# Another order of the head's work, and two exchanged branch arms, in a two-layer GraphSAGE kernel with residual and LayerNorm

### What is the reference?

```python
def sage_conv(x, edge_index, Wl, bl, Wr):
    src, dst = (edge_index[0], edge_index[1])
    msg = x[src]
    agg = jax.ops.segment_sum(msg, dst, num_segments=N_NODES)
    cnt = jax.ops.segment_sum(jnp.ones((edge_index.shape[1],), x.dtype), dst, num_segments=N_NODES)
    agg = agg / jnp.maximum(cnt, 1.0)[:, None]
    return agg @ Wl.T + bl + x @ Wr.T
h = sage_conv(x, edge_index, W1l, b1l, W1r)
h = jax.nn.relu(h)
out = sage_conv(h, edge_index, W2l, b2l, W2r)
return _layernorm(x + out, axis=-1)
```

### What was edited?

The plan of the head is another one: the count of the later panes (C 1) goes behind the first product, and the pieces M, P, D, O and J go later among the transposes and products. VectorE's order follows: the second `find_rows` comes after the first two maxima, one more table is made ahead of the flag, and behind it tables and low parts take turns. The test of the flag is turned round on all five engines, so that the usual path's code stands directly behind it and the general path's in the other arm. The output stage, which stood once behind both arms, becomes a function `finish` that each arm calls, so its code is there twice; on SyncE the last store and the final waits stay behind the arms.

```diff
@@ -358,7 +358,7 @@
 
         def first_plan():
 
-            plan = [("C", 0), ("C", 1), ("T", 0), ("T", 1), ("X", (0, 0)), ("X", (0, 1)), ("U", (0, 0)), ("U", (0, 1)),
+            plan = [("C", 0), ("T", 0), ("T", 1), ("X", (0, 0)), ("X", (0, 1)), ("U", (0, 0)), ("C", 1), ("U", (0, 1)),
                     ("R", 0), ("U", (0, 2)), ("U", (0, 3)), ("W", 0), ("W", 1), ("G", 0)]
             made = 2
             rest = []
@@ -367,8 +367,8 @@
                 if s == 1:
                     rest += [("T", 2), ("T", 3)]
             rest += [("T", k) for k in range(4, WBANKS)]
-            after = {5: [("M", 0)], 7: [("P", 0)], 9: [("D", 0), ("S", 0)], 10: [("O", 0)], 12: [("J", 0), ("S", 1)],
-                     14: [("S", 2)], 16: [("S", 3)], 18: [("S", 4)], len(rest) - 1: [("R", 1)]}
+            after = {8: [("M", 0)], 10: [("P", 0)], 11: [("S", 0)], 12: [("D", 0)], 13: [("O", 0), ("S", 1)],
+                     15: [("J", 0), ("S", 2)], 17: [("S", 3)], 19: [("S", 4)], len(rest) - 1: [("R", 1)]}
             for i, piece in enumerate(rest):
                 plan.append(piece)
@@ -529,9 +529,49 @@
                 load_z(0)
                 load_z(1)
 
+            def store_out(q):
+                s, n = ORDER[q]
+                a = node_of(s, n)
+                sp.wait_ge(normed, q + 1)
+                sprayed(y[:, q % TPS, :], out[a:a + T, :], out_stored[q % TPS], True)
+
...
-            with sp.If(slow > 0):
+            with sp.If(slow < 1):
+                load_xs(0)
+                store_weights()
+                sp.wait_ge(window_stored, WPS)
+                spill(0)
+                for s in range(NG):
+                    step(s, True)
+                finish()
+            with sp.Else():
                 store_weights()
                 sp.wait_ge(all_padded, 2)
                 edges(dst_all, dst, E, all_in)
...
-                if q + TPS < ST:
-                    sp.wait_ge(out_stored[q % TPS], 32 * (q // TPS + 1))
-                    load_res(q + TPS)
+                finish()
+
+            store_out(ST - 1)
             for n in range(TPS):
                 sp.wait_ge(out_stored[n], 32 * len(range(n, ST, TPS)))
 
...
-            with pool.If(slow > 0):
-                G.memset(dst_all, FAR).then_inc(all_padded, 1)
-                G.memset(src_all, 0).then_inc(all_padded, 1)
-                for s in range(NG):
-                    add_b2(s, False)
-            with pool.Else():
+            with pool.If(slow < 1):
                 gather(2)
                 for s in range(NG):
                     if s + 3 < NG:
                         gather(s + 3)
                     add_b2(s, True)
-
+            with pool.Else():
+                G.memset(dst_all, FAR).then_inc(all_padded, 1)
+                G.memset(src_all, 0).then_inc(all_padded, 1)
+                for s in range(NG):
+                    add_b2(s, False)
 
         @block.vector
@@ -869,9 +877,9 @@
             then(V.tensor_tensor(disorder, dst_i, dst_next, ALU.is_gt))
             then(V.tensor_reduce(odd, disorder, AX.X, ALU.add))
             find_edges(0, 1, near_in[0], 1)
-            find_rows(1, NG, 2)
             max_piece(0)
             max_piece(1)
+            find_rows(1, NG, 2)
             dve.wait_ge(tables_ready, 3)
             join_rows(0)
             take_slots(0)
@@ -887,30 +895,99 @@
             find_scale(0)
             hot_batch(0, 6)
             take_scale(0)
+            hot_batch(0, 7)
             dve.wait_ge(ends_summed, 1)
             then(V.tensor_tensor(pane_edges[0:GS, :], bank[DEG][0:GS, AT_END:AT_END + NG], first_edge[0:GS, 0:NG],
                                  ALU.subtract))
             then(V.tensor_scalar(pane_over[0:GS, :], pane_edges[0:GS, :], float(CAP), None, ALU.is_gt))
             then(V.tensor_reduce(pane_most[0:GS, :], pane_over[0:GS, :], AX.X, ALU.max))
             V.tensor_tensor(odd[0:GS, :], odd[0:GS, :], pane_most[0:GS, :], ALU.add).then_inc(odd_ready, 1)
-            hot_batch(0, 7)
+            hot_batch(0, 8)
             dve.wait_ge(odd_summed, 1)
             V.tensor_copy(flag, bank[DEG][0:1, AT_ODD:AT_ODD + 1]).then_inc(flag_ready, 1)
 
             def finish_first():
-                hot_batch(0, 8)
                 join_rows(1)
-                for i in range(9, batches_in(0)):
-                    hot_batch(0, i)
                 for c in range(NSPLIT):
+                    if 9 + c < batches_in(0):
+                        hot_batch(0, 9 + c)
+                    if c == 4:
+                        take_slots(1)
                     dve.wait_ge(high_ready, c + 1)
                     low_part(x_in[0:T, c * XC:(c + 1) * XC, :], c * XC, XC, 0)
-                    if c == 1:
-                        take_slots(1)
+
...
             dve.wait_ge(flag_ready, 1)
             slow = dve.value_load(flag[0:1, 0:1])
-            with dve.If(slow > 0):
+            with dve.If(slow < 1):
+                finish_first()
+                for s in range(NG):
+                    step(s, True)
+                finish()
+            with dve.Else():
...
```

More of the change, by code:

```diff
@@ L530, in prefetch_z, with finish, load_res @@
                 load_z(1)
+            def store_out(q):
[3 more added lines that the diff above has]
+                sprayed(y[:, q % TPS, :], out[a:a + T, :], out_stored[q % TPS], True)
+            def finish():
+                sp.wait_ge(z_stored[0], 32 * (NFULL * TPS // 2 + 1))
+                for c in range(2, NSPLIT):
+                    sp.wait_ge(low_ready, NSPLIT + c)
+                    load_z(c)
+                    if c == 2:
+                        sp.wait_ge(r_added, ST)
+                        for s, n in LATER:
+                            sprayed(xs_of(s)[:, n, :], r_dram[:, s * TPS + n, :], r_stored, True)
+                sp.wait_ge(zr_summed, NFULL * TPS + 1)
+                sp.dma_start(counts[:, 0:2 * STRIP].rearrange("p (s c) -> p s c", s=2),
+                             early_dram.rearrange("s p c -> p s c")).then_inc(early_back, 16)
+                def load_res(q):
+                    s, n = ORDER[q]
+                    sprayed(y[:, q % TPS, :], r_dram[:, s * TPS + n, :], res_in[q % TPS])
+                sp.wait_ge(r_stored, 32 * (NFULL + len(LATER)))
+                for q in range(TPS):
+                    load_res(q)
+                for q in range(ST - 1):
+                    store_out(q)
+                    if q + TPS < ST:
+                        sp.wait_ge(out_stored[q % TPS], 32 * (q // TPS + 1))
+                        load_res(q + TPS)
             sp.wait_ge(flag_ready, 1)
             slow = sp.value_load(flag[0:1, 0:1])
-            with sp.If(slow > 0):
+            with sp.If(slow < 1):
[7 more added lines that the diff above has]
+            with sp.Else():
                 store_weights()
@@ L900, in finish_first, with finish, join, aggregate_stats @@
             def finish_first():
-                hot_batch(0, 8)
                 join_rows(1)
-                for i in range(9, batches_in(0)):
-                    hot_batch(0, i)
                 for c in range(NSPLIT):
+                    if 9 + c < batches_in(0):
+                        hot_batch(0, 9 + c)
+                    if c == 4:
+                        take_slots(1)
                     dve.wait_ge(high_ready, c + 1)
                     low_part(x_in[0:T, c * XC:(c + 1) * XC, :], c * XC, XC, 0)
-                    if c == 1:
-                        take_slots(1)
+            def finish():
+                dve.wait_ge(r_added, NOW)
+                dve.wait_ge(zmax_taken, len(LATER))
+                V.tensor_reduce(amax[:, 1:2], zmax, AX.X, ALU.max).then_inc(zmax_ready, 1)
+                find_scale(1)
+                take_scale(1)
+                dve.wait_ge(high_ready, NSPLIT + 1)
+                low_part(z_in[0][0:T, 0:1, :], 0, 1, 1)
+                for c in range(NSPLIT):
+                    dve.wait_ge(high_ready, NSPLIT + c + 2)
+                    if c == 0:
+                        low_part(z_in[0][0:T, 1:XC, :], 1, XC - 1, 1)
+                        for i, (s, n) in enumerate(LATER):
+                            dve.wait_ge(later_summed, i + 1)
+                            here = xs_of(s)[0:T, n, :]
+                            V.tensor_tensor(here, bank[LATER_BANK[i]][0:T, 0:D], here, ALU.add).then_inc(r_added, 1)
+                    else:
+                        low_part(z_in[c % 2][0:T, :, :], c * XC, XC, 1)
+                dve.wait_ge(unscale_ready, 2)
+                V.tensor_scalar(udegree, rdegree, scale[:, 3:4], None, ALU.mult).then_inc(udegree_ready, 1)
+                dve.wait_ge(udegree_ready, 1)
+                def join(q):
+                    s, n = ORDER[q]
+                    row, b = y[0:T, q % TPS, :], bank[q % 8]
+                    per_node = udegree[0:T, s * TPS + n:s * TPS + n + 1]
+                    dve.wait_ge(out_summed, q + 1)
```

(141 more changed lines are left out.)

### What does the profiler show before the change?

One profiled execution on the slowest core, in us unless ns is written; L12 is line 12 of the kernel. 1 busy time (PEld: TensorE's weight loads), 2 busy tenths in 40 slices (PEclk: granted clock), 3 DMA queues, 4 the chain that ended last, 5 costly groups with the idle time before them and its releaser, 6 DMA issues.

```text
span 545.4 us, 6743 instructions
## 1 busy us (share of the span) xinstructions
PE 512.0 (94%) x2630; PEld 291.8 (53%) x2630; DVE 236.1 (43%) x541; ACT 170.6 (31%) x319; POOL 48.4 (9%) x40
## 2 busy tenths in 40 slices
PE   2967688999999999999999999999999999999995
PEld 2634354545554554455455544544965666666663
DVE  4663268654465565364544424100143163323232
ACT  1345472342334334322533342311223031111111
POOL 5601102000210220040001000010000000000000
PEclk9997799999999999999999999999999999999999
DMA  6670218002731300130021001200538722111211
GB/s 156 115 180 8 51 58 340 0 11 67 280 136 38 103 1 0 29 93 1 9 67 38 0 11 45 60 11 9 142 80 302 306 81 80 47 52 44 56 42 34
DMA packets 23710, 43.44 MB, mean 80 GB/s; under 512 B 3280, under 2 KB 20810, under 8 KB 22907
## 3 DMA queue, kind: packets, MB, share of 16 engines
q1 hardware_dynamic: 21723, 41.53, 25.2%
q0 software_dynamic: 896, 0.90, 0.7%
q10 hardware_dynamic: 1056, 0.53, 0.3%
HBM read 24.85 MB, written 18.10 MB: 79 GB/s over the span
## 4 chain that ended last, share of the span: by engine, by line
PE 88%; DVE 5%; ACT 2%; DMA 2%; issue 1%; SPq 0%; ACTq 0%; DVEq 0%
PE bank L1163 87%; DVE parts L765 2%; DVE work L758 1%; ACT parts L1050 1%; DMA work<-z_rows 1%; DMA counts<-in_dst 1%; DVE counts L853 1%; PE bank L1187 0%; DVE piece_max L696 0%; PE bank L1198 0%; ACT counts L1057 0%; ACT counts L1043 0%; PE bank L1323 0%; ACT work L1154 0%; ACT counts L1047 0%
## 5 line engine op out<-in xcount | busy, mean ns | idle before, releaser
L1163 PE MATMUL bank<-counts 128*128 128x500 f32 (+4 forms) x450 | 192.3, 561 | 3.8 <-ACT counts L1043 3.6
L758 DVE TENSOR_TENSOR work<-work 128x1024 f16<-128x1024 f16 (+4 forms) x164 | 105.0, 686 | 106.6 <-PE bank L1163 106.5
L1163 PE MATMUL bank<-counts,parts 125*128 125x500 f16 (+1 forms) x700 | 145.7, 351 | 1.4 <-ACT counts L1057 1.4
L1163 PE MATMUL bank<-parts,counts 125*125 125x512 f16 x625 | 135.5, 379 | 1.0 <-DVE parts L765 1.0
L1057 ACT CAST counts<-bank 128x500 f16<-128x500 f32 (+1 forms) x157 | 90.0, 577 | 116.8 <-PE bank L1163 116.8
L1163 PEld LDWEIGHTS bank<-parts,counts 125*125 125x125 f16 x625 | 85.1, 136 | 51.1 <-DVE parts L765 1.9
L1163 PEld LDWEIGHTS bank<-counts 128*128 128x128 f32 (+2 forms) x450 | 77.4, 192 | 57.6 <-issue 50.0
L1163 PEld LDWEIGHTS bank<-counts,parts 125*128 125x128 f16 x700 | 61.5, 97 | 55.2 <-issue 2.9
L1163 PEld LDWEIGHTS bank<-work 128*128 128x128 f16 x625 | 49.0, 100 | 59.8 <-issue 41.7
L1163 PE MATMUL bank<-work 128*128 128x125 f16 x625 | 62.5, 223 | 4.3 <-DVE work L758 2.1
L988 DVE SCALAR_TENSOR_TENSOR work<-bank,udegree,work 125x256 f32<-125x256 f32 x25 | 12.1, 483 | 77.0 <-PE bank L1163 59.7
(11 more groups left out here) (105 smaller groups left out, 219.4 us busy)
## 6 DMA issues: line engine op xcount, KB each, us to landing
counts_strips<-counts SPq DMA_DIRECT2D x2, 3125.0 KB, 13.8
counts<-counts_strips SPq DMA_DIRECT2D x1, 6250.0 KB, 19.6
z_rows<-counts SPq DMA_DIRECT2D x25, 120.0 KB
work<-z_rows SPq DMA_DIRECT2D x5, 600.0 KB
work<-residual_rows SPq DMA_DIRECT2D x25, 120.0 KB
out_dram<-work SPq DMA_DIRECT2D x25, 120.0 KB
xs<-in_x SPq DMA_DIRECT2D x6, 480.0 KB
residual_rows<-xs SPq DMA_DIRECT2D x5, 480.0 KB
```

Source lines behind the costliest of these rows:

```text
L758: return V.tensor_tensor(hot[:, at % 2, 0:pairs, :, 0:r], each, mine, ALU.is_equal)
L1163: return M.matmul(o, a, b, start=start, stop=stop)
```

### What were the times without the change?

| | before |
|---|---|
| time, median of 3 runs | 549.82 us (548.61 to 549.87) |
| the profiled execution's own time | 547.29 us |
| its span | 545.4 us |
| busy: TensorE, VectorE, ScalarE, GpSimd | 94%, 43%, 31%, 9% |
| mean granted TensorE clock | 0.986 of full speed |

### Faster or slower?

The kernel now needs 2.5% less time.

The kernel takes 535.69 us, median of 4 runs (534.84 to 536.41), against 549.64 us before on the same chips: 14.0 us less, a ratio of 0.9749 with a 95% interval of 0.9728 to 0.977. The mean granted clock of TensorE went from 0.986 to 0.994.

What follows compares the result with a forecast made beforehand. TensorE was taken to bound the kernel, so time won in the head reaches the end. Waits of 10.3 us plus 2.5 us for the clock less 3.3 us gave 9.5 us gain: 540.3 us, range 535.0 to 546.0.

Steps and rivals of the forecast that it cites:

- count of the later panes: Head, TensorE's first wait of 10.2 us: 2.7 us goes as weight and feature transposes stand ahead; 7.5 us for edges stays.
- maximum of x: Head, TensorE's 3.6 us wait for the maximum: all filled, since that transpose moves three pieces back in the plan.
- ScalarE's feature copies: Head, TensorE's three waits for ScalarE's copies of features: 1.5 us was expected to go.
- tables: Head, TensorE's wait for one-hot tables: 1.5 us goes because VectorE alternates tables with low parts.
- pause at the flag: Head, TensorE's 2.1 us wait called issue, the jump to the far arm: 1 us won back.
- new waits elsewhere: 3.3 us set against the gain: transposes meet DMA that has not landed, and the first chunk's rows arrive no earlier.
- clock: TensorE's slow matmuls after the waits near 40 us: 2.5 us back if it no longer pauses there.
- The jump over the general arm: At the end of each engine's work: runs beside the last store and should cost little; no size given.
- The strongest way to a slower kernel: Head's waits all return as others, and ScalarE's 3.39 us of fetching moves uncovered to the end: about 552 us.

### Why was the prediction right in direction and in its main mechanism, and 4.6 us too careful?

Forecast were 540.3 us with a range of 535.0 to 546.0; measured were 535.69 us, 0.7 us inside the low end. Forecast gain 9.5 us, measured 14.0 us.

**The main cause.** The time was lost in the head, where TensorE waited for the scale of x and for the flag. The change puts the pieces that make them three places later among transposes and products, so TensorE has work until their inputs are there. With the new order alone and the branch arms as before the kernel took 536.9 us against 549.11 us: 12.2 of the 14.0 us. With the pieces of the scale and the flag put back into their old places in the new kernel, and VectorE's tables and low parts with them, it took 545.4 us, so 10.3 us of the gain hang on them; VectorE's turns between tables and low parts are about 1.5 us of these (536.88 us with the low parts in one row again), which leaves some 8.8 us for the places. These are differences between runs, and taking one from the other supposes that the parts do not act on each other. Exchanging the arms alone gave 2.8 us (546.27 us), and 1.2 us on top of the order (536.9 to 535.7 us), which is within the noise of these two; in the spans it is 2.4 us.

**The bound.** The prediction held that TensorE sets the time and that whatever the head wins reaches the end. It does reach TensorE's end: behind the head TensorE is busy for 451.33 us in both traces, in stretches of 452.57 and 452.05 us.

**The waits, term by term.** The forecast added up TensorE's waits that should go, took off 3.3 us for new ones and added a term for the clock. Here it stands against what the two traces show in the first 110 us:

| term | forecast | measured |
|---|---|---|
| count of the later panes | 2.7 | 2.8 |
| maximum of x | 3.6 | 2.9 |
| ScalarE's feature copies | 1.5 | 1.2 |
| tables | 1.5 | 1.8 |
| pause at the flag | 1.0 | 2.1 |
| scale: spreading and reading it (1.6 and 1.1) | left out | 2.7 |
| sum | 10.3 | 13.5 |
| new waits elsewhere | -3.3 | -3.6 |
| clock | 2.5 | 3.6 |
| all | 9.5 | 13.5 |

With 0.5 us behind the head that makes the 14.0 us by which TensorE ends sooner in this pair of traces. The step that failed is the list of waits: it took the five longest rows and left out two shorter ones of the same chain, 1.6 us while VectorE turns the maximum into a scale and 1.1 us while it reads the scale back. Both fell to nothing, because the pieces moved together; these 2.7 us are the largest part of the 4.0 us between the two sums. The pause at the flag and the clock were each sized 1.1 us too low, and the other terms give back 0.9 us. These are rows of the kernel before, beside the one for ScalarE's stores of windows:

```profile
PE bank L1163 <- DVE srow L672: 1.6, 1, 1.6
PE bank L1163 <- ACT counts L1057: 1.4, 1, 1.4
PE bank L1163 <- DVE scale L678: 1.1, 1, 1.1
```

The new waits had the right size, but only one had its source named: 1.6 us for the load of W1l, which TensorE now reaches at 34.3 us, is a transpose that meets a load not landed. The other 2.0 us are for ScalarE's stores of windows, which grew from 1.4 to 3.4 us; the forecast had named the rows of the first chunk instead, and TensorE does not wait for them in the trace after. That the sum of the two was near 3.3 us is in part luck.

**The wait for the maximum.** The forecast took the 3.6 us for the wait for the maximum of x. Only a part of it is. In the kernel the transpose of the maxima waits for two things, the maximum and VectorE's reading of the degrees from the same bank, and in the trace before the maximum is there at 38.43 us, while the degrees are read only behind the search for the edges of the later panes:

```profile
38.27 0.16 DVE L883 TENSOR_REDUCE amax<-piece_max 125x1 f32<-125x4 f32 x1
38.34 0.55 DVE L686 TENSOR_TENSOR counts<-counts,pane_dst 100x384 f32<-100x384 int32 x1
...
39.80 0.15 DVE L736 TENSOR_SCALAR degree<-bank 125x4 f32<-125x4 f32 x1
```

The transpose starts at 40.10 us, 1.7 us behind the maximum. VectorE has this order in the kernel after too, where the wait that is left is 0.7 us. Reading the degrees ahead of that search was not run.

**The count's place.** Its term, the count of the later panes, is right in the list of waits and misleading as a cause. In the kernel after, work behind it starts 2.3 us sooner. Yet with the count's place and the arms changed and the scale, the flag and VectorE's tables put back the kernel gained only 3.7 us, 0.9 us more than by the arms alone, which is within the noise. In that run VectorE waited for the last load of x at 34.78 us and TensorE's wait ahead of the transpose of the maxima grew from 3.64 to 3.97 us. The 1.2 us by which this transpose still came sooner were lost to the clock, which was granted at 0.65 from 40 to 57 us instead of 0.80. What it is worth once those pieces have moved was not run by itself.

**The pause at the flag.** Forecast was that about half of the 2.1 us for which TensorE stands where it reads the flag and branches would come back; all of it did, and ScalarE's 3.39 us too. With the order changed and the arms not, TensorE's pause is 3.18 us and four matmuls behind it take 3.44 us instead of 1.89. What ends the pause is not in the list of waits, but in the trace before, packets of the code queues pass in these microseconds (6 between 48 and 62 us, against 2 in the same stretch after). The Trainium skill says in "Runtime: NRT & Kernel Launch", section "Instruction fetch mechanics", that a taken branch to a target outside the instructions held on chip forces a DMA fetch before the engine can go on. The trace agrees: with the path that is taken directly behind the test there is no pause in any of the four kernels that were laid out so. Which engine's code those packets carried is not shown.

**The clock.** The term was sized at 2.5 us. By the busy time of the same matmuls it is 3.6 us: 512.00 us of busy time before, 508.37 us after. Ahead of the first chunk's transposes the kernel after lost 0.4 us by it and behind them it won 4.0 us. The four 128x500 f32 matmuls that took 3.64 us take 1.89 us, and the granted clock between the first W1l transpose and the first product of the aggregation is 0.95 instead of 0.83. These are the two levels of the engine, 1.2 and 2.4 GHz, and the lower one came in the kernel before after waits of 3.6, 1.6 and 1.1 us. "TensorE: Matmul & The Clock Gate" of the Trainium skill, in "Part 1: The HAM clock gate", has it so that low activity throttles the array and activity releases it; the trace agrees. That the clock is a cost of its own was tested by filling the old waits of the kernel before with matmuls whose results nobody reads: the stretch from the maxima to the flag shrank from 15.6 to 13.0 us. In the total time this did not show (550.09 against 549.34 us): a new pause of 3.15 us came up behind the flag, and eight later products took 3.37 us instead of 1.85. How much the clock is worth by itself in the total time stays open; 2.6 us in that stretch is measured.

**The end.** The jump over the general arm was forecast to cost little. It costs 0.5 us: from TensorE's last matmul to the end of the span it is 6.8 us with the arms exchanged, with either order, and 6.3 us without. A second cost was in no term: outside the span the kernel after spends 2.8 to 3.3 us in each of its four executions, and 2.9 to 3.4 us with the low parts in one row, while every execution of the other kernels whose span is on record, those with only the arms exchanged or only the order changed among them, has 1.8 to 2.0 us there. It takes about 1.1 us of the gain; its cause stays open. The strongest way to a slower kernel, ScalarE's pause of 3.39 us uncovered at the end, did not come about.

### What carries over to other kernels?

Where an in-order engine waits for a chain that runs back and forth with another engine (reduce, transpose, scale, spread), add up every wait of the chain, the short ones too: they go together when the pieces move later as one, and the engine's clock is held besides. Before starting work earlier, find the load or the result that sets the next wait; time won ahead of it is only waited out, and a longer wait can cost the clock besides. Where an instruction waits for two results, look which one came last: the longer job may long be done, and the short one may only stand behind other work. Put the path that is taken directly behind its test, and read the pause at a branch from the trace with each edit, since the place of the code moves it.

### What was not expected of the hardware?

- The pause at a branch is no constant. TensorE's pause behind the flag was 2.06 us in the kernel before and 3.18 us with the new order alone. With filling matmuls put in ahead of the flag it was 2.02 us, and with fewer of them 2.20 us plus a second one of 3.15 us, two matmuls on. With the usual path directly behind the test there was none. The second pause ended 0.7 us after a packet of code; that the end of the code on chip had come is argued from this, not shown.
- The same first eight products of the head took 3.62 us in the profiled run before and 5.67 us in that of the shorter filling, two kernels whose work is the same up to there, while the column of the granted clock reads 1.00 for the first 20 us in both. The clock at the start is read from durations, not from that column, and 2 us between two runs can lie there. The kernel before had the fast start in its trace and the kernel after the slow one for its first four products (3.70 us, the next four 1.92 us).
- A fuller TensorE and a higher mean clock need not be time: with the longer filling the kernel had a mean clock of 0.992 against 0.986 in the profiled executions and took 548.85 us against 549.11 us.
